# Third column part, output weights, router's weights and a down weights' split, each one step later

## The edit

Five places in the plan, and one wait:

- the lower halves of the third column part (`w` 2, 2 and 3, 2) come behind `proj` 2 and `ffn` 0 instead of ahead of `proj` 2; the high halves stay;
- the output weights' two halves (`wh` 5, `w` 5) come behind `ffn` 2 instead of ahead of it;
- in the last block `comb` comes behind the last `ffn` part instead of ahead of `ffn` 4;
- `w2d` comes behind `gated` 2 instead of ahead of it, and `w2l` behind `gated` 3;
- GpSimd waits, before its first product, for the lower halves of two column parts instead of all three.

```diff
             ("wh", 2, 0), ("wh", 3, 0), ("w", 2, 0), ("w", 3, 0), ("proj", 0), ("wh", 2, 1), ("wh", 3, 1), ("w", 2, 1), ("w", 3, 1),
-            ("proj", 1), ("wh", 2, 2), ("wh", 3, 2), ("w", 2, 2), ("w", 3, 2), ("proj", 2), ("ffn", 0, 0), ("ffn", 0, 1),
-            ("proj", 3), ("wh", 5), ("w", 5),
-            ("ffn", 0, 2), ("wp", 0), ("ffn", 0, 3), ("ls", 1), ("wp", 1), ("ffn", 0, 4), ("wp", 2), ("ffn", 0, 5), ("ln", 1),
+            ("proj", 1), ("wh", 2, 2), ("wh", 3, 2), ("proj", 2), ("ffn", 0, 0), ("w", 2, 2), ("w", 3, 2), ("ffn", 0, 1),
+            ("proj", 3),
+            ("ffn", 0, 2), ("wh", 5), ("w", 5), ("wp", 0), ("ffn", 0, 3), ("ls", 1), ("wp", 1), ("ffn", 0, 4), ("wp", 2), ("ffn", 0, 5), ("ln", 1),
...
-    plan += [("ffn", b, 3), ("comb", b), ("ffn", b, 4), ("kv", b), ("kvx",), ("qT", 0, 0), ("qT", 0, 1), ("ffn", b, 5)]
-    plan += [("out", 0, 0), ("ffn", b, 6), ("out", 0, 1), ("ffn", b, 7), ("ffn", b, MS), ("oT", 0, 0), ("oT", 0, 1)]
+    plan += [("ffn", b, 3), ("ffn", b, 4), ("kv", b), ("kvx",), ("qT", 0, 0), ("qT", 0, 1), ("ffn", b, 5)]
+    plan += [("out", 0, 0), ("ffn", b, 6), ("out", 0, 1), ("ffn", b, 7), ("ffn", b, MS), ("comb", b), ("oT", 0, 0), ("oT", 0, 1)]
...
-        plan += scaled + gated(b, 2) + high + [("k", b, 0), ("vs", b)] + lower + gated(b, 3) + nxt["oT"] + nxt["oT'"]
+        plan += gated(b, 2) + scaled + high + [("k", b, 0), ("vs", b)] + gated(b, 3) + lower + nxt["oT"] + nxt["oT'"]
...
                     if n == 0:
 
-                        wait(pool, "w_lo", ("w", 3, 2))
+                        wait(pool, "w_lo", ("w", 3, 1))
```

## What the kernel has to compute

```python
xn = layernorm(x)                                   # x: 1 x 2048 x 256, fp32
# layer 0: linear attention (16 heads) and a feed-forward beside it
q = xn @ Wqk + bqk; v = silu(xn @ Wv + bv); u = silu(xn @ Wu + bu)
q = k = elu(heads(q))
kv = einsum('bhnd,bhne->bhde', k, heads(v))         # summed over all tokens
out = layernorm(einsum('bhnd,bhde->bhne', q, kv)) * ln_g + ln_b
attn0 = (u * out) @ Wo + bo
logits = xn @ router_weight.T                       # 8 experts, top 2
comb = sum(softmax(top2(logits)))
ffn0 = mlp(xn, sh_gate, sh_up, sh_down) + mlp(xn, r_gate, r_up, r_down) * comb
x = x + attn0 + ffn0
xn = layernorm(x)
# layer 1: causal attention with a latent of 64, 16 heads of 16, and a feed-forward
x = x + causal_attention(xn) @ W_o_w.T + W_o_b
x = x + (silu((xn @ gate_w.T) * gate_s) * (xn @ up_w.T) * up_s) @ down_w.T * down_s
```

## The kernel as it stood

| what | value |
|---|---|
| time, median of 3 | 832.93 us (832.77 to 833.58) |
| the profiled execution: its time, its span | 835.29 us, 833.1 us |
| TensorE (PE) busy | 787.1 us, 94% |
| VectorE (DVE) busy | 655.3 us, 79% |
| ScalarE (ACT) busy | 434.5 us, 52% |
| GpSimd (POOL) busy | 233.5 us, 28% |
| granted TensorE clock, mean | 0.992 of full speed |
| chain that ended last | PE 46%, DVE 7%, issue 2%, ACT 2% |

### One profiled run, no edit

How to read it: one execution, slowest core, us unless ns; L and a number is a source line. 1 busy time by engine, 2 the same in 40 slices (tenths; PEclk the granted TensorE clock), 3 DMA queues, 4 the chain that set the end, 5 groups by cost and what they waited for, 6 DMA issues and landing times.

```text
span 833.1 us, 16688 instructions
## 1 busy us (share of the span) xinstructions
PE 787.1 (94%) x5912; PEld 545.3 (65%) x5912; DVE 655.3 (79%) x1580; ACT 434.5 (52%) x918; POOL 233.5 (28%) x286
## 2 busy tenths in 40 slices
PE   4799999998998999998999999999999999999997
PEld 3579898897886889885655555555554555555545
DVE  5777877668767676776699998999999899999733
ACT  3341423313433332322277765777776677777884
POOL 0664755535344353422011111111010000100021
PEclk9999999998999999999999999999999999999999
DMA  9700000003021222652434331445553323211011
GB/s 313 249 0 2 0 2 0 1 1 121 1 66 62 76 76 77 168 150 74 114 78 89 78 77 30 99 102 123 108 117 70 76 53 66 55 28 26 5 25 51
DMA packets 65314, 60.60 MB, mean 73 GB/s; under 512 B 39889, under 2 KB 49873, under 8 KB 64145
## 3 DMA queue, kind: packets, MB, share of 16 engines
q1 hardware_dynamic: 65232, 59.55, 28.2%
HBM read 44.71 MB, written 18.74 MB: 76 GB/s over the span
## 4 chain that ended last, share of the span: by engine, by line
PE 46%; DVE 7%; issue 2%; ACT 2%; SPq 1%; POOL 1%; DMA 0%; ACTq 0%; DVEq 0%; POOLq 0%
PE bank L986 17%; PE bank L953 7%; PE pairB L953 4%; PE pairA L953 4%; DVE mxp L1409 3%; PE bank L964 3%; PE bank L588 3%; PE pairB L964 2%; PE pairA L964 2%; DVE junk L1415 1%; PE pairA L588 1%; PE pairB L588 1%; ACT pr L1142 1%; SPq L725 1%; SPq L759 1%
## 5 line engine op out<-in xcount | busy, mean ns | idle before, releaser
L1142 ACT ACTIVATE pr<-bank 128x512 f32<-128x512 f32 (+3 forms) x268 | 140.2, 549 | 53.0 <-PE bank L964 51.0
L986 PE MATMUL bank<-pr,vv 128*32 128x256 f32 (+1 forms) x2304 | 164.3, 373 | 2.1 <-ACT cxT L1152 2.1
L1569 POOL TENSOR_SCALAR_AFFINE_SELECT pr<-pr 128x256 f32<-128x256 f32 x128 | 50.6, 406 | 370.7 <-ACT pr L1142 370.3
L1142 ACT ACTIVATE pr<-pairB 128x512 f32<-128x512 f32 (+3 forms) x187 | 97.2, 538 | 35.3 <-PE pairB L964 31.4
L1409 DVE TENSOR_REDUCE mxp<-bank 128x1 f32<-128x512 f32 x162 | 108.5, 684 | 7.4 <-PE bank L953 7.0
L1142 ACT ACTIVATE pr<-pairA 128x512 f32<-128x512 f32 (+3 forms) x185 | 99.6, 551 | 23.7 <-PE pairA L964 20.4
L986 PEld LDWEIGHTS bank<-pr,vv 128*32 128x32 f32 x2304 | 65.7, 109 | 69.7 <-issue 30.9
L1409 DVE TENSOR_REDUCE mxp<-pairB 128x1 f32<-128x512 f32 x112 | 75.8, 683 | 2.8 <-PE pairB L953 2.6
L1409 DVE TENSOR_REDUCE mxp<-pairA 128x1 f32<-128x512 f32 x110 | 74.4, 683 | 0.7 <-PE pairA L953 0.7
L1415 DVE CUSTOM_DVE_ANT_0 junk<-bank,cmask 128x384 bf16<-128x384 f32 (+3 forms) x128 | 62.8, 506 | 9.9 <-PE bank L953 9.0
L1524 POOL TENSOR_TENSOR hT<-hr,hT 128x512 fp32r<-128x512 f32 x36 | 46.5, 1292 | 65.2 <-ACT hT L1062 65.2
(11 more groups left out here) (213 smaller groups left out, 1778.5 us busy)
## 6 DMA issues: line engine op xcount, KB each, us to landing
scr_k<-qks SPq DMA_DIRECT2D x24, 256.0 KB
qs_early<-scr_q SPq DMA_DIRECT2D x44, 126.0 KB
scr_q<-qks SPq DMA_DIRECT2D x18, 256.0 KB
ks_late<-scr_k SPq DMA_DIRECT2D x12, 384.0 KB
ks<-scr_k SPq DMA_DIRECT2D x8, 512.0 KB
ks_late<-scr_k SPq DMA_DIRECT2D x8, 512.0 KB
qs_early<-mall SPq DMA_DIRECT2D x176, 0.5 KB, 2.0
qs_late<-scr_q SPq DMA_DIRECT2D x20, 126.0 KB
```

Of the source, the lines that this page charges most:

```text
L986: mm = pe.matmul(bank[0][32 * c:32 * c + 32, lo - hf * 2 * P:2 * P], vv[:, kt, 2 * p + e, :], pr[:, g % 4, e, lo:(hf + 1) * 2 * P], start= ...
L1142: act.activation(pr[:, g % 4, e, off:], bank_of(step, e)[:, off:], ACT.Exp, scale=QK_SCALE)\
L1569: pool.affine_select(out=square, in_=square, compare_op=ALU.is_ge, fill=0.0, base=0, pattern=[[0, 2], [1, P]], channel_multiplier=-1).then ...
```

## Expected

TensorE, busy for 94% of the span, was taken as the bound, so a removed pause should shift everything behind it. Opening 5.3, router's weights 0.3 and down weights' split 1.3 sum to 6.9 us, giving 826.2 us, range 823.5 to 829.5.

## Measured

Run time went down by 0.51%.

| | before | after |
|---|---|---|
| time, median | 832.85 us (832.53 to 833.58) | 829.05 us (828.08 to 829.28) |
| ratio | | 0.9949, 95% interval 0.9935 to 0.9963 |
| the profiled execution: time, span | 835.29 us, 833.1 us | 828.08 us, 826.4 us |

The kernel became 3.8 us faster by the medians. The two profiled spans differ by more, 6.7 us. The profiled execution of the kernel before (835.29 us) was slower than each of its four timed runs (833.58 at most), and that of after was the fastest of its own; the three other executions of after had spans of 827.2 to 827.6 us and a mean granted clock of 0.993 to 0.994, against 0.998 in the profile. So places and waits are read from the traces here, and sizes of the whole from the timed runs.

A forecast was written before the change was run, and what follows sets the result against it.

The forecast's parts named there:

- the largest term: Block 0's opening, up to the first transposes of block 1: 5.3 us of the predicted sum.
- The opening: GpSimd starts 4.6 us earlier, third part's split delays ffn 1 by up to 2 us; transposes 5 to 5.5 us earlier.
- the slower case: Moved splits hold up the hT halves, the clock falls anyway, router's weights cost 2 us: about 835 us, chance 0.03.
- The clock in the opening: TensorE's clock no longer falls after the opening's pauses: about 1.6 us of the 5 to 5.5 us.
- The router's weights: 1.1 us off the wait at 203.63, about 1 us lost before TensorE's next halves; 2 us if the clock stays up.
- The second down weights' split: Placed behind gated 3, it removes a 1.48 us pause on TensorE; 1.3 us in the sum.

The follow-up runs named there:

- the first experiments: Opening's part, router's weights and second down weights' split, each alone, and the whole change with ffn 1's tanh first; one chip, kernel before at 833.16 us median.

## Looking back

### Why the time fell by half of what was predicted

The prediction was 826.2 us, 6.9 us less; measured were 829.05 us, 3.8 us less, inside the range of 823.5 to 829.5. (6.9 off the timed 832.93 us is 826.0; 826.2 counts from the profiled span of 833.1.) The direction and the order of the terms were right, and the size of the largest term was wrong.

**Main cause of the measured gain.** In the opening GpSimd's first product waits for two column parts instead of three. It starts at 21.64 instead of 26.51 us, so VectorE's wait before the sums of the third tile's projections (`proj` 2) falls from 2.94 to 0.69 us. With the opening's part of the change alone (that wait, and the moved splits of the third part and of the output weights) the kernel took 831.04 us against 833.16, 2.1 us less (ratio 0.9967); with the router's weights moved alone 833.07 us (0.9995); with the second down weights' split moved alone 832.21 us (0.9989). In the traces GpSimd's new wait, with nothing moved, shortened the way from the first tile's sums on VectorE to the first transposes of the second block of tokens by 2.00 us, and the whole opening's part by 2.44. In the time that wait alone gave 0.95 us (832.74 against 833.69, ratio 0.9986, 0.9977 to 0.9995), so how the time's 2.1 us divide between it and the moved splits isn't settled.

**The opening, predicted 5 to 5.5 us, was 1.9 to 2.4 us in the traces.** This is the step that failed. GpSimd's release did what was foretold: VectorE took up the first gate and up part (`ffn` 0) 4.27 us earlier, 4.6 foretold. But it took up the second (`ffn` 1), behind the moved splits of the third part, only 1.37 us earlier: the splits delayed it by 2.90 us, where "up to 2" was written. At the transposes 1.86 us were left. TensorE's pauses in this stretch (2.64 and 2.96 us before) are waits for VectorE, and moving VectorE's work about takes none of it away. VectorE's idle time in the stretch fell by 3.0 us (9.91 to 6.91), and its busy time rose by 1.14 us for the same 51 instructions. Two things kept the splits from falling into idle time:

- the splits of the third part, 0.96 and 0.95 us before, took 1.52 and 1.49 us because GpSimd's sums, released early, ran beside them. With GpSimd held back until they were written they took 0.95 us each, and the transposes came 1.20 us earlier than with the change. The prediction has no such term;
- ScalarE's first high half waits for those splits, and the tanh of `ffn` 1 is queued behind it, so VectorE idled 1.24 us behind the splits (1.18 before the change, in the same place). With the tanh placed first that idle time was gone and the transposes came 1.89 us earlier, 0.57 of it from a split that ran unhindered. The kernel took 826.53 us, 2.5 us less than with the change, and 1.7 us less where the mean granted clock was the same 0.998. The prediction did name this waiting, as a danger of the slower case.

The move of the output weights' split exchanged one pause for another: VectorE idled 1.22 us for ScalarE's high half at the new place, and the 1.18 us it had idled before `ffn` 3 were gone.

**The clock in the opening, predicted to stay up and give 1.6 us of that term.** It fell again in the trace of the change: 2.11 and 2.69 us for six matmuls that take about 1.5 at the upper level. But the fall cost nothing at the transposes. From VectorE's start on `ffn` 1 to the transposes it took 20.39 us with the change and 20.40 with the opening's part alone, where the clock fell on the way, and 20.39 with the tanh first and 20.31 with GpSimd held back, where it held. TensorE was waiting for VectorE there, so on this way there were no 1.6 us to be had from the clock.

**The router's weights, predicted 0.3 us net, or 2 with the clock.** The two pauses came as foretold: that of 2.14 us ahead of the first set of twelve products became 0.97, and 1.06 us was lost before the output products. In the trace of the change the clock also held there, which was worth over 3 us: from the first to the second set it took 4.15 us instead of 7.33. Moved alone, the router's weights are worth 0.1 us in the time (ratio 0.9995, 0.9986 to 1.0003). In that kernel's profile the clock held near 202 us and fell near 256 us, where the kernel before had held it; whether such exchanges are the reason isn't shown.

**The second down weights' split, predicted 1.3 us.** About right: 1.66 us in the trace of that part alone, 0.95 us in its time, which the interval doesn't tell from none (ratio 0.9976 to 1.0002). The pause of 1.48 us went as foretold. The pause of 1.98 us before the transposes, not counted in the prediction, shrank to 0.60 us; a new one of 0.64 us, and one that grew from 0.36 to 0.71, took some back.

**Why the profiles show 6.7 us.** The profiled execution of the kernel before had a span of 833.1 us; the 23 executions of that kernel timed beside the first experiments lay between 830.6 and 833.0, with a median of 831.3. The profiled one of the change had 826.4, the others 827.2 to 827.6. The agreement of 6.7 with the predicted 6.9 is chance.

### What to carry to other kernels

Before the pauses of the busiest engine are added up as gain, find the engine that it waits for and follow that one's queue from the gain to the end of the stretch. Work taken away in front of one step and put behind it comes back in full unless it lands in idle time (2.90 of 4.27 us here), and in such a stretch a lower clock of TensorE can cost nothing. After a step is moved, look at what stands behind it in each in-order queue; a wait at the head of ScalarE's queue held up a tanh that needed nothing of it, for 1.24 us of VectorE's time. And when GpSimd is let go earlier, its operations meet VectorE's, so take both at their durations side by side.

### What the runs showed of the hardware

VectorE and GpSimd held each other up by whole operations. In the trace of the change GpSimd's sum `vn` ran from 28.91 to 29.63; the split `wg` beside it began at 28.93 and took 1.52 us, and 29.63 plus its lone 0.95 is 30.58, close to its end at 30.45. GpSimd's next sum, 0.72 us when alone, took 1.46 beside it. In the kernel with GpSimd's wait alone one split took 2.04 us. The Trainium skill, "SBUF — State Buffer", section "SBUF: two separate sides", says that the two engines share a pair of ports, that an instruction has it for its whole length, and that VectorE takes part with operations that have two SBUF inputs, against one of GpSimd's that reads SBUF; the splits and the sums are such, and the traces agree. The sums that read a PSUM bank took 0.69 us with GpSimd idle or busy, which agrees as well. An operation with one SBUF input isn't free of it in these traces: `zr`, a TENSOR_SCALAR of 128x256, took 0.29 us at 18.02 and 1.22 us at 35.49, beside GpSimd's `hT`.

The granted clock fell in different places in profiles whose plans are the same at that place. "Fell" means that the mean granted clock, read in slices of 5 us of that kernel's trace, was below 0.99 in a slice there:

| kernel | opening | near 200 us (pause before it) | near 256 us (pause) | 380 to 405 us |
|---|---|---|---|---|
| before | fell | fell (2.14) | held (1.98) | fell |
| the change | fell | held (0.97) | held (0.60) | held |
| opening's part | fell | fell (2.13) | fell (2.03) | fell |
| router's weights | fell | held (0.98) | fell (2.03) | fell |
| down weights' split | fell | fell (2.13) | held (0.60) | fell |
| change, tanh first | held | held (0.97) | held (0.55) | fell |
| GpSimd's wait | fell | held (2.13) | fell (2.03) | fell |
| change, GpSimd held back | held | held (0.97), fell at 217 | held (0.60) | fell |

Near 200 us it fell in three of four profiles with a pause of over 2 us and in none of the four with a pause of about 1 us. Near 256 us it was three of four with a pause of about 2 us, and none of the four with 0.6 us or less. It fell once behind shorter ones: with GpSimd held back, at 217 us, behind pauses of 0.70 and 1.05 us, and 24 output products took 4.60 instead of 3.10 us. So in these profiles the falls near 200 and 256 us came with the longer pauses only, and one profile of each kernel can't tell how often. The Trainium skill, "TensorE: Matmul & The Clock Gate", section "What's actually happening", says that the number of matmuls at the lower clock at a kernel's start varies between runs of one kernel. The mean granted clock of the kernel before varies too, from 0.987 to 0.994 over its executions.
